# Store order on SyncE, statistics made earlier, and the filter's matrix built one stage ahead

## What was changed

In the projection, SP's stores of queries and features move from lag 4 to lag 3, and the queries' store goes ahead of the rows' store. In the scan, the outputs of tile T - 1 are stored after the load of keys and queries of tile T + 2 and not ahead of it. The statistics of the image's first channel tile are made by ACT in the pools' stage, as sums of values and of squares, and those of the second by DVE ahead of the wait for the weights' loads. The weights' mean over channels is made once by PE, and DVE adds it to both channel tiles, where PE made centred weights twice and ACT copied them out. The filter's tap matrix is loaded and built in the finish's set-up.

```diff
 # pools, ACT
+                act.wait_ge(dve_step, per_tile)
+                step = Steps(act, first_step)
+                for i in range(7):
+                    step(nc.scalar.activation(junk[i % 2][:], x[:, 0, i * 1792:(i + 1) * 1792], ACT.Identity,
+                                              accum_out=parts[:, i:i + 1]))
...
+                for i in range(7):
+                    step(nc.scalar.activation(junk[i % 2][:], x[:, 0, i * 1792:(i + 1) * 1792], ACT.Square, bias=k.first[:, 2:3],
+                                              accum_out=parts[:, i:i + 1]))
...
 # projection, SP
-                in_step([(5, store_rows), (4, store_q), (4, store_features)], TILES)
+                in_step([(3, store_q), (5, store_rows), (3, store_features)], TILES)
 # projection, ACT
-                act.wait_ge(w_cent, 1)
-                for t in range(CT):
-                    nc.scalar.copy(wc[:, t, 0:512], pq[t][:, 0:512])
-                    nc.scalar.copy(wc[:, t, 512:PROJ], pv[t][:, 0:PROJ - 512]).then_inc(w_done, 1)
 # projection, PE
-                    for t in range(CT):
-                        for c in range(CT):
-                            nc.tensor.matmul(b[t][:, 0:n], k.minus_mean[:], wl[:, c, lo:lo + n], start=(c == 0), stop=False)
-                        nc.tensor.matmul(b[t][:, 0:n], k.ident[:], wl[:, t, lo:lo + n], start=False, stop=True)
+                    for c in range(CT):
+                        last = nc.tensor.matmul(b[0][:, 0:n], k.minus_mean[:], wl[:, c, lo:lo + n], start=(c == 0), stop=(c == CT - 1))
+                last.then_inc(w_cent, 1)
+                norm.on_pe(pe)
+                for lo, n in ((0, 512), (512, PROJ - 512)):
                     for c in range(CT):
                         last = nc.tensor.matmul(pt[lo // 512][:, 0:n], lnb[:, c, :], wT[:, c, lo:lo + n],
                                                 start=(c == 0), stop=(c == CT - 1))
                 last.then_inc(w_cent, 1)
-                norm.on_pe(pe)
 # projection, DVE
+                norm.block_stats(1).then_inc(dve_prepared, 1)
                 dve.wait_ge(loaded, n_loads)
...
-                norm.block_stats(0)
                 dve.wait_ge(w_read, CT)
                 for t in range(CT):
                     last = nc.vector.tensor_scalar(wl[:, t, :], wT[:, t, :], ln_w[:, t:t + 1], None, ALU.mult)
                 last.then_inc(w_scaled, 1)
-                norm.on_dve(dve, norm.block_stats(1))
+                dve.wait_ge(w_scaled, 1)
+                dve.wait_ge(dve_prepared, 1)
+                norm.on_dve(dve, None, k.first[:, 0:2])
+                dve.wait_ge(dve_prepared, 2)
                 dve.wait_ge(w_cent, 1)
+                for t in range(CT):
+                    nc.vector.tensor_tensor(wc[:, t, 0:512], wl[:, t, 0:512], pq[0][:, 0:512], ALU.add)
+                    last = nc.vector.tensor_tensor(wc[:, t, 512:PROJ], wl[:, t, 512:PROJ], pv[0][:, 0:PROJ - 512], ALU.add)
+                last.then_inc(w_done, 1)
+                dve.wait_ge(w_cent, 2)
 # scan, SP, tile(T, p)
                     if T < TILES - 2:
                         sp.wait_ge(raw_done, 2 * T + 2)
                         sp.wait_ge(kqE_ready, 4 * T + 4)
                         load_kq(sp, T + 2, p)
+                    if T > 0:
+                        store_outputs(T - 1, 1 - p)
+                    if T < TILES - 2:
                         sp.wait_ge(grad_ready, (T + 1) * CH)
                         load_rows(sp, T + 2, p)
-                    sp.wait_ge(zb_ready, (T + 1) * 2)
-                    out = k.zb_dram[bass.ds(T, 1)].rearrange("o (n t) (h d) -> h (o t) n d", n=CH, d=HD)
-                    for h in range(HEADS):
-                        sp.dma_start(out[h], zb[h * CS:(h + 1) * CS, p, :, :]).then_inc(zb_stored[p], 16)
 # finish: the loads of taps and tap_w follow the five loads of weights on SP; on DVE, behind b_read and ahead of the first sums
+                dve.wait_ge(taps_loaded, 32)
+                step(nc.vector.tensor_scalar(matrix[:], taps[:, 0, :], tap_w[:, TAPS ** 2 - 1:TAPS ** 2], None, ALU.mult))
+                for n in range(1, TAPS ** 2):
+                    w = tap_w[:, TAPS ** 2 - 1 - n:TAPS ** 2 - n]
+                    step(nc.vector.scalar_tensor_tensor(out=matrix[:], in0=taps[:, n, :], scalar=w, in1=matrix[:],
+                                                        op0=ALU.mult, op1=ALU.add))
 # filter: the same two loads and 16 operations, and PE's wait for the matrix, are gone
```

More of the change, by code:

```diff
@@ L409, in max_pools @@
         cleared, copied, based, dve_step = sem("pool_cleared"), sem("pool_copied"), sem("pool_based"), sem("dve_step_pool")
+        first_step = sem("first_tile_step")
+        junk = [ctx.enter_context(nc.psum_tensor(f"pool_junk{i}", [P, 4 * 448], F32)) for i in range(2)]
+        parts = k.first[:, 3:10]
         x, small = k.x, k.small
@@ L447, in _ @@
                                          bias=small["d"][:, t:t + 1]).then_inc(based, 1)
+                act.wait_ge(dve_step, per_tile)
[3 more added lines that the diff above has]
+                                              accum_out=parts[:, i:i + 1]))
+                step(nc.scalar.activation(junk[0][:, 0:7], parts, ACT.Identity, scale=1.0 / N, accum_out=k.first[:, 0:1]))
+                step(nc.scalar.activation(junk[1][:, 0:7], parts, ACT.Identity, scale=-1.0 / N, accum_out=k.first[:, 2:3]))
+                for i in range(7):
+                    step(nc.scalar.activation(junk[i % 2][:], x[:, 0, i * 1792:(i + 1) * 1792], ACT.Square, bias=k.first[:, 2:3],
+                                              accum_out=parts[:, i:i + 1]))
+                step(nc.scalar.activation(junk[0][:, 0:7], parts, ACT.Identity, scale=1.0 / N, accum_out=k.first[:, 1:2]))
             @block.vector
@@ L559, in block_stats, with on_dve @@
         return last
-    def on_dve(self, dve, last=None):
+    def on_dve(self, dve, last=None, ready=None):
         nc, small = self.nc, self.k.small
@@ L567, in on_dve @@
         for t in range(CT):
-            step(nc.vector.bn_aggr(self.agg[:, t, :], self.k.bn[:, t, :, :]))
+            if t == 0 and ready is not None:
+                step(nc.vector.tensor_copy(self.agg[:, t, :], ready))
+            else:
+                step(nc.vector.bn_aggr(self.agg[:, t, :], self.k.bn[:, t, :, :]))
         nc.vector.tensor_copy(self.stats[:].rearrange("p (s t) -> p t s", t=CT), self.agg[:]).then_inc(self.k.norm.stats, 1)
@@ L616, in project_tokens @@
         w_read, w_cent, set_up = sem("w_read"), sem("w_cent"), sem("proj_set_up")
-        w_target, g_scaled = sem("w_target"), sem("g_scaled")
+        w_target, dve_prepared = sem("w_target"), sem("dve_prepared")
         xf_ready, proj_done, var_ready, rstd_ready = (sem(n) for n in ("xf_ready", "proj_done", "var_ready", "rstd_ready"))
@@ L766, in _ @@
                 last.then_inc(w_cent, 1)
-                norm.on_pe(pe)
-                pe.wait_ge(w_done, CT)
                 pe.wait_ge(w_target, 1)
@@ L808, in _ @@
                     nc.vector.tensor_scalar(lnb[:, t, :], k.ones[:], ln_b[:, t:t + 1], None, ALU.mult)
-                nc.vector.tensor_scalar(g_row[:], g_row[:], U_SCALE, None, ALU.mult).then_inc(g_scaled, 1)
-                dve.wait_ge(g_scaled, 1)
-                norm.block_stats(0)
+                nc.vector.tensor_scalar(g_row[:], g_row[:], U_SCALE, None, ALU.mult).then_inc(dve_prepared, 1)
                 dve.wait_ge(w_read, CT)
@@ L830, in _ @@
                                                scalar=-1.0 / HD, in1=heads(bias[:, values]), op0=ALU.mult, op1=ALU.add)
-                dve.wait_ge(w_done, CT)
+                dve.wait_ge(w_done, 1)
                 for t in range(CT):
@@ L997, in _, with store_outputs @@
                     load_kq(sp, T, T)
+                def store_outputs(T, p):
+                    sp.wait_ge(zb_ready, (T + 1) * 2)
+                    out = k.zb_dram[bass.ds(T, 1)].rearrange("o (n t) (h d) -> h (o t) n d", n=CH, d=HD)
+                    for h in range(HEADS):
+                        sp.dma_start(out[h], zb[h * CS:(h + 1) * CS, p, :, :]).then_inc(zb_stored[p], 16)
                 def tile(T, p):
@@ L1003, in tile @@
                         load_kq(sp, T + 2, p)
+                    if T > 0:
+                        store_outputs(T - 1, 1 - p)
+                    if T < TILES - 2:
                         sp.wait_ge(grad_ready, (T + 1) * CH)
                         load_rows(sp, T + 2, p)
-                    sp.wait_ge(zb_ready, (T + 1) * 2)
-                    out = k.zb_dram[bass.ds(T, 1)].rearrange("o (n t) (h d) -> h (o t) n d", n=CH, d=HD)
-                    for h in range(HEADS):
-                        sp.dma_start(out[h], zb[h * CS:(h + 1) * CS, p, :, :]).then_inc(zb_stored[p], 16)
                 over_tiles(tile)
+                store_outputs(TILES - 1, 1)
                 for p in range(2):
@@ L1336, with tap_table @@
 GT = 7
+TAPS = 4
+PAD0 = 2
+BLK = 8
```

(30 more changed lines are left out.)

## The computation

```python
x = x + _L0_conv_ref(_gn(x), ...)    # gate by window attention
x = x + _L1_conv_ref(_gn(x), ...)    # max pools of several sizes
x = x + _L2_conv_ref(_gn(x), ...)    # layer norm, q/k/v and rate projections, rope, scan, layer norm, o projection
x = x + _L3_conv_ref(_gn(x), kernel) # 4 x 4 filter of each channel
...
def step(carry, inp):                # the scan, one chunk of 16 tokens
    W1c, b1c = carry
    xq, xk, xv, et = inp
    Z1 = xk @ W1c + b1c
    grad = _ln_l2_bwd(Z1, xv - xk, g, bb)
    Attn1 = jnp.tril(xq @ xk.swapaxes(-1, -2))
    b1_bar = b1c - jnp.tril(et) @ grad
    Z1_bar = xq @ W1c - et * Attn1 @ grad + b1_bar
    last_eta = et[..., -1, :, None]
    W1n = W1c - (last_eta * xk).swapaxes(-1, -2) @ grad
    b1n = b1c - (last_eta * grad).sum(-2, keepdims=True)
    return ((W1n, b1n), xq + _ln(Z1_bar, g, bb, EPS_IN))
```

## Baseline

| what | us |
|---|---|
| median of three runs (lowest to highest) | 3072.05 (3068.62 to 3075.06) |
| the profiled execution, its own time | 3071.32 |
| its span | 3069.5 |
| end of the pools, to the first projecting matmul | 562.77 to 613.66 |
| first and last store of rotated queries (98 tiles) | 625.16 and 1105.54 |
| PE's turn of keys and queries, two tiles running, before the stores hold it | 629.08, 633.02 |
| scan, first and last chunk on DVE | 1126.87 to 2682.34 |
| median of a store of rotated queries, issue to landing | 2.1 |
| DVE busy in the span | 2526.3 |
| PE busy in the span | 2184.8 |

### Profiler output for the unedited kernel

The page is one execution under the profiler, slowest core; times in us unless marked ns, Lnnn a source line. Parts: engine busy times, 40 slices in busy tenths (PEclk is TensorE's granted clock), DMA queues, the critical chain, the costliest instruction groups (busy, mean ns, idle before and its releaser), DMA issues. The chain is left out here.

```text
span 3069.5 us, 123916 instructions
## 1 busy us (share of the span) xinstructions
PE 2184.8 (71%) x49504; PEld 1536.0 (50%) x49504; DVE 2526.3 (82%) x10178; ACT 1508.2 (49%) x5241; POOL 738.3 (24%) x938
## 2 busy tenths in 40 slices
PE   1000000288888859999999999999999999947889
PEld 0000000165556546666666666666666666623389
DVE  6999999867767758888888888888888888869966
ACT  5100200055555546666666666666666666535455
POOL 0000000077778731111111111111111111145400
PEclk9555555599999965555555555555555555577889
DMA  4000000133333332222222222222222222143212
GB/s 174 0 0 0 0 0 0 56 110 134 141 132 140 133 98 49 48 48 48 45 48 48 49 46 47 46 48 49 48 46 46 48 48 49 35 150 122 72 74 103
DMA packets 380296, 197.80 MB, mean 64 GB/s; under 512 B 260288, under 2 KB 349640, under 8 KB 378568
## 3 DMA queue, kind: packets, MB, share of 16 engines
q1 hardware_dynamic: 378488, 189.41, 22.2%
q10 hardware_dynamic: 1232, 0.46, 0.1%
HBM read 98.21 MB, written 91.52 MB: 62 GB/s over the span
## 5 line engine op out<-in xcount | busy, mean ns | idle before, releaser
L1099 ACT ACTIVATE scan_sc_root<-scan_st 128x1 f32<-128x1 f32 x784 | 159.0, 203 | 520.2 <-DVE scan_st L1304 520.2
L1031 POOL TENSOR_TENSOR scan_lhs<-scan_raw_sb,scan_pair_mask 128x128 f32<-128x128 f32 x392 | 172.8, 462 | 972.5 <-ACT scan_raw_sb L1074 972.5
L1157 PE MATMUL scan_zbar_ps<-scan_grad_sum,constants 32*32 32x128 f32 x1568 | 358.5, 406 | 0.0
L753 PE MATMUL ps_qk<-constants,proj_w_nat 128*128 128x128 f32 x8 | 2.2, 435 | 498.2 <-DMA proj_g_column<-in_ttt_w_dram 498.2
L1184 PE MATMUL scan_w_ps<-scan_grad,scan_lhs_scaled 32*64 32x32 f32 x6264 | 341.8, 300 | 0.0
L1178 PE MATMUL scan_z_ps<-scan_grad,scan_lhs_scaled 32*32 32x32 f32 x6264 | 258.2, 246 | 99.8 <-DVE scan_grad L1321 85.8
L460 DVE SCALAR_TENSOR_TENSOR pool<-pool,limits 128x12768 f32<-128x12768 f32 (+2 forms) x24 | 322.1, 13422 | 2.4 <-POOL pool L398 1.6
L1109 ACT ACTIVATE scan_lhs_scaled<-scan_lhs,scan_sc_rq 128x128 f32<-128x128 f32 x784 | 315.1, 402 | 8.9 <-DVE scan_sc_rq L1309 2.0
L1302 DVE CUSTOM_DVE_ANT_0 scan_sc_y<-scan_z_ps,scan_g_lr 128x32 f32<-128x32 f32 x784 | 149.6, 191 | 155.6 <-PE scan_z_ps L1178 144.4
L1173 PEld LDWEIGHTS scan_zbar_ps<-scan_w_state,scan_kq_blocks 64*32 64x32 f32 x6272 | 154.7, 137 | 237.2 <-issue 224.5
L1184 PEld LDWEIGHTS scan_w_ps<-scan_grad,scan_lhs_scaled 32*64 32x64 f32 x6264 | 237.1, 199 | 50.0
(11 more groups left out here) (298 smaller groups left out, 5731.6 us busy)
## 6 DMA issues: line engine op xcount, KB each, us to landing
dram_scan_rows<-proj_row SPq DMA_DIRECT2D x98, 272.0 KB, 2.1
scan_rows<-dram_scan_rows SPq DMA_DIRECT2D x784, 34.0 KB, 2.1
dram_kq_features<-proj_kqT SPq DMA_DIRECT2D x98, 256.0 KB, 2.3
scan_kq_compact<-dram_kq_features SPq DMA_DIRECT2D x196, 128.0 KB, 2.5
image<-in_x_dram SPq DMA_DIRECT2D x8, 1568.0 KB, 20.3
dram_q_tokens<-proj_qk_rotated SPq DMA_DIRECT2D x98, 128.0 KB, 2.1
dram_scan_outputs<-scan_zbar SPq DMA_DIRECT2D x784, 16.0 KB, 1.6
fin_z<-dram_scan_outputs SPq DMA_DIRECT2D x14, 896.0 KB, 5.0
```

Of the source, the lines that this page charges most:

```text
L1157: last = nc.tensor.matmul(zb_ps[half][rows_of(r), 0:HALF * HD], k.pair_ones[rows_of(r)], gsum[rows_of(r), at:at + HALF, :].rearrange("p n ...
```

## A guess before measuring

With the projection's store loop cut, POOL was taken to bound it at 4.1 us a tile, PE close behind at 3.94, estimated as 4.25. The sum was 3072 - 68 - 15 - 12 + 1 = 2978 us, range 2948 to 3010.

## On the chip

The edit saved 4.2% of the run time.

| | kernel before | changed kernel |
|---|---|---|
| median, us | 3072.05 (3068.62 to 3075.06) | 2943.29 (2941.17 to 2945.08) |
| profiled execution, us | 3071.32 | 2941.17 |
| its span, us | 3069.5 | 2939.4 |

The ratio is 0.9581, with a 95% interval of 0.9559 to 0.9603: the change saves 129 us, where 94 were forecast, and the time lies 5 us under the low end of the range.

A forecast was written before the change was run, and what follows sets the result against it.

The forecast's parts named there:

- the order of SP's stores in the projection: Projection: issuing the queries' store as soon as rotate ends cuts a loop through SP, saving 68 us over 97 tiles.
- the size of the new pace: Projection: a tile was estimated at 4.25 us instead of 4.95, 0.7 less, 68 us over 97 tiles.
- the loop: Projection, through SP: rotate, POOL's target, rows' store, queries' store, its landing, next rotate but one; 4.6 us from rotate's start.
- POOL's work in a tile: Projection: 1.26 and 0.81, about 1.45 for cosines and 0.55 for the root, 4.1 us in all, bounding the tile.
- The step from 4.1 to 4.25 us: Projection: from POOL's summed work of 4.1 us to the estimated tile time of 4.25 us.
- lets the next rotate but one go: Projection: the queries' store issued at 856.77 lands 2.1 us later and was said to free the next rotate but one.
- The preparation: Before projecting: one 14.85 us statistics pass leaves DVE, the other moves into the loads' time; start near 598, 15 us saved.
- The scan: Scan: earlier load of keys and queries should save 12 us of DVE's 18.4 us in 48 waits for the mean.
- The finish and the filter: Tap matrix, 4.78 us of DVE: delays the finish by about 3, frees the filter's start of about 2, loss 1.
- The strongest way to the slower side: Projection: later rows' store holds ACT's rates by 0.4 us a tile, 39 us, and contention eats the loop's gain; 3084 us.

## Looking back

### Why the prediction was wrong

**The main cause is the one that was named, the order of SP's stores in the projection.** The new order alone, put into the kernel before, took 2972.28 us where that kernel took 3066.24 on the same chip: 94 us, where the whole change saved 129 us on the chip of the main measurement. With the old order put back into the changed kernel, one run took 3044.82 us, with 4.96 us a tile. In the old order a tile's rotated queries were stored only behind the rows of the tile before it, and these were ready only when POOL had already rotated the tile after it. With two buffers for rotated tiles, the next rotate waited until that store had landed. A third buffer, with every store left in its old place, took 2971.55 us, the same gain; that shows the wait for the buffer as the cause, and not the traffic or SP's rate. Nor does it matter whether the queries' store stands ahead of the rows' store: with the stores of queries and features one step earlier and the rows still first, the kernel took 2968.80 us.

**The step that failed is the size of the new pace.** The forecast said that a tile would take 4.25 us once the loop is cut, 0.7 less than 4.95 and 68 us over 97 tiles. It came to 3.93 us, which is 99 us by the distance of the stores, and 95.9 us of stage: 28 of the 35 us by which the gain was put too low. Two terms were too large.

- POOL's work in a tile was added up as 4.1 us from the lengths of its four records, about 0.2 us too much. But one POOL operation starts before the record of the one ahead of it ends: 802.29 plus 1.27 is 803.56, and the next starts at 803.52. From start to start the four take 3.92 us, and this is the period. The rows of the kernel before already said so, with 854.30 to 855.52 for a rotate of 1.26 us. Added lengths overstate a full engine here by 0.04 us an operation.
- The step from 4.1 to 4.25 us, 0.15 us, was given no reason. Nothing of the kind is there: neither POOL nor PE has an idle stretch in 300 us. Stretched issues on SP and late landings, which had made 4.95 us a tile out of steady ones of 4.7, still occur (12 of the 98 feature stores take over 0.6 us to issue, up to 1.6, and one row store lands late enough for ACT to wait 2.6 us), but no full engine waits behind them.

The right pace stood beside the estimate: two turns of keys and queries on PE were 3.94 us apart before the stores held the loop. That this and POOL's 3.92 agree so closely is a matter of this kernel. Extra work on either lengthened the tile, by 0.51 us for POOL and by 0.43 us for PE.

**One sentence of the loop was also misread.** The forecast said of the landing of a queries' store that it lets the next rotate but one go; so read, the loop would span two tiles and hold nothing at 4.6 us. The store issued at 856.77 was that of the tile before the one rotated at 854.30, so its landing freed the very next rotate, at 860.19. The loop's 4.6 us, from a rotate's start to that landing, were rightly taken as one tile's time all the same.

**The preparation was sized a little short:** 15 us forecast, 19.0 measured. Projecting starts at 594.65 and not near 598. The mechanism is as forecast, one pass of 14.85 us gone from DVE and the other moved into the loads' time. DVE's last pass over the image now ends at 578.05, where it ended at 602.41, 24.4 us earlier; from there to projecting takes 16.6 us instead of 11.3, since the weights' mean and the additions now stand there. The forecast gave no price for either part, so which of them it had wrong by 4 us is open.

**The scan was sized a little short too:** 12 us forecast, 15.1 measured. The load of keys and queries now goes out ahead of the eight output stores. DVE's wait for the mean of the gradients' sum gave 8.4 us, less than forecast, and its wait for z (a chunk's first product on PE) gave 7.6, which the sum had left out. PE itself had waited for that load 22 times in 98 tiles, 13.2 us, and not at every second tile's end. No run changes the scan's order alone, but the stage goes with it: the four traces with the new order have 1540.4 to 1544.7 us, the four with the old one 1553.5 to 1555.9. With the projection's order put back and the scan's new one kept, the two waits were 10.3 and 139.0 us; with the projection's order changed alone, 14.9 and 144.1.

**The finish and the filter came out near the forecast by luck,** +3.9 and -4.0 us where about +3 and -2 were forecast. The forecast had the finish delayed by the 4.78 us of operations on the tap matrix. But they took 8.54 us there, since one of them was held by POOL, as the last section tells. Where none was held, in the changed kernel with the extra matmuls on PE, they took 4.78 us and the finish 237.4, 0.2 us more than before: their own length costs nearly nothing, and the held one the rest. In the filter PE began 2.4 us earlier, and its second strip of 14 transposes took 2.02 us instead of 3.31, with a granted clock of 0.77 of full speed in the 12 us around it where 15 us of the kernel before show 0.57. So part of the gain goes with the clock. The same filter took 146.0 us in the changed kernel, with a granted clock of 0.93 in the first 15 us of its transposes (2803.4 to 2818.4), and 151.7 us with the extra matmuls, with 0.50, the lower level of 1.2 GHz throughout (2844.1 to 2859.1); 0.91 and 0.76 in two other runs went with 146.1 and 147.7 us. In the 10 us ahead PE was busy for about 2 us in each, so what raises the clock sooner stays open.

**The strongest way to the slower side did not come.** It was that the rows' store, now behind the queries' store, holds ACT's rates and makes 3084 us. The rows' store did move there, and ACT did wait for it, 20.7 us in 17 waits over the projection (16.2 us in 21 waits before). Those waits fell into ACT's idle time, 99 us in 300, and cost nothing.

A buffer waits for the landing of its store and not for the issue: before, the queries' store of 128 KB was issued in 0.43 us and took 2.1 us to its landing (medians). The Trainium skill, DMA: Bandwidth & Descriptors, section Anatomy of one DMA — SWDGE (gpsimd) path, puts most of a transfer's fixed cost of about 2 us into the wait for the receipt of the last write. That is said of transfers issued by GpSimd, and these are issued by SP; the size is alike, and no run here splits the 2.1 us into its parts.

### What to carry to other kernels

Where a queue issues several kinds of store in a fixed order, write down for each which tile's data the one ahead of it waits for: a store that stands behind the work of a later tile closes a loop over a reused buffer, and either a smaller lag or one more buffer opens it. A pace set by such a loop shows as no engine being full, here 257 and 235 of 300 us. When a loop is cut, size the new pace by the distances from start to start on the busiest engine, not by the sum of its records, and look for a stretch that the loop did not yet hold, as at the start of a pipeline. Keep an allowance for pauses only where a row shows one that stays. When work moves to an idle place, look at what runs beside it there.

### What the runs showed of the hardware

A short DVE operation was held for the whole of a long POOL operation that started with it. These rows are of the changed kernel's timeline in the finish, POOL's and then DVE's:

```profile
2574.06 3.96 POOL L1464 TENSOR_TENSOR fin_q<-fin_q,fin_ttt_b_row 128x1792 f32<-128x1792 f32 x1 [14.82 <-DMA fin_q<-dram_q_tokens]
...
2574.06 4.05 DVE L1564 SCALAR_TENSOR_TENSOR tap_matrix<-fin_taps,fin_tap_w,tap_matrix 128x64 f32<-128x64 f32 x1
2578.14 2.02 DVE L1568 TENSOR_REDUCE fin_ss<-fin_sq 128x56 f32<-128x1792 f32 x1
```

The 15 operations on the tap matrix have a median of 0.285 us each in this run, and one has 4.05 us: it starts at 2574.06 with POOL's addition and ends 0.09 us after it. Both read two tensors from SBUF. This one operation makes the 15 cost 8.54 us in the finish where they cost 4.78 in the filter of the kernel before. One was held in the changed kernel with the old order of stores and in the one with more POOL work too, for 3.86 us each, and the finish took 241.3 us in both. In the changed kernel with more PE work POOL's addition begins as the last of the 15 ends, and none is held; a reduction that reads one tensor runs beside POOL in 2.02 us, as it does alone:

```profile
2613.17 4.78 DVE L1567 SCALAR_TENSOR_TENSOR tap_matrix<-fin_taps,fin_tap_w,tap_matrix 128x64 f32<-128x64 f32 x15
...
2617.92 3.97 POOL L1467 TENSOR_TENSOR fin_q<-fin_q,fin_ttt_b_row 128x1792 f32<-128x1792 f32 x1 [14.26 <-DMA fin_q<-dram_q_tokens]
...
2617.98 2.02 DVE L1571 TENSOR_REDUCE fin_ss<-fin_sq 128x56 f32<-128x1792 f32 x1
```

The Trainium skill, GPSIMD Engine Reference, section Specifications, says that GpSimd's SBUF interfaces are shared with VectorE, with contention for a DVE instruction with two SBUF inputs. The two rows agree with it, and here the DVE operation did not run slower but waited until POOL was done.

The same holds in the projection, in both directions, and there it is part of the pace. These rows are of the kernel before, where some tiles have the two engines apart; the rows of `proj_row` are POOL's target, those of `proj_rope_a` its cosines, and the DVE rows are the two halves of the sine part of the rope, each with two inputs in SBUF.

```profile
850.95 0.63 POOL L698 TENSOR_TENSOR proj_row<-proj_u,proj_row 128x256 f32<-128x256 f32 x1
...
851.54 1.27 POOL L685 TENSOR_TENSOR proj_rope_a<-proj_qk,proj_rope 128x512 f32<-128x512 f32 x1
...
854.41 2.20 DVE L876 TENSOR_TENSOR proj_rope_b<-proj_qk,proj_rope 128x256 f32<-128x256 f32 x2
...
855.52 0.81 POOL L698 TENSOR_TENSOR proj_row<-proj_u,proj_row 128x256 f32<-128x256 f32 x1
...
856.30 1.45 POOL L685 TENSOR_TENSOR proj_rope_a<-proj_qk,proj_rope 128x512 f32<-128x512 f32 x1
...
859.36 0.75 DVE L876 TENSOR_TENSOR proj_rope_b<-proj_qk,proj_rope 128x256 f32<-128x256 f32 x2
```

The two halves together take 0.75 us with POOL idle and 2.20 us beside it. POOL's target and cosines take 0.63 and 1.27 us, but 0.81 and 1.45 us when they start while such a half is under way, 0.18 us more each. In the changed kernel 95 of 98 targets and 97 of 98 cosines start so. About 0.36 us of POOL's 3.92 us a tile is therefore, by estimate from these rows, waiting for DVE and not POOL's own work.

A store that is issued right behind another one lands later, and the rate makes no difference here. In the same 300 us of the projection the rate rose from 137 to 171 GB/s with the change, and the median landing of the queries' store fell from 2.1 to 1.7 us. Two runs separate the two: the kernel before with the stores of queries and features one step earlier, once with the rows' store of 272 KB still ahead of the queries' store (in the old order by 0.36 us, 856.41 and 856.77) and once with the queries' store first. Both moved 172 GB/s, and the median landing was 2.1 and 1.7 us. The Trainium skill, DMA: Bandwidth & Descriptors, section Latency and other measured facts, says that a lighter load on HBM makes the fixed cost smaller. These runs do not show that: behind the rows' store it is 2.1 us at 137 and at 172 GB/s.
